# A graph layer on one core: f32 sums by node, and another order of TensorE's tick

## The diff under test

The one-hots by node become f32 (before: bf16), and the message enters the products by node whole, as f32; the two subtractions and their buffers go. The transposes of the one-hots read the upper bf16 halves. On VectorE the one-hots of octet k come before the weighing of k-3; on TensorE the order within a tick is new.

```diff
-        of_node = [bench[:, s * half:(s + 1) * half].bitcast(bf16).rearrange(...) for s in range(EH)]
+        of_node = [bench[:, 2 * s * half:2 * (s + 1) * half].rearrange("p (t n) -> p t n", n=P) for s in range(EH)]
...
-                dve.wait_ge(message_made, k + 1)
-                nc.vector.tensor_tensor(message_left[d][:, :, :], message[d][:, :, :], upper(message[d]),
-                                        ALU.subtract).then_inc(left2_made, 1)
-                dve.wait_ge(left2_made, k + 1)
-                nc.vector.tensor_tensor(message_low[d][:, :, :], message_left[d][:, :, :], upper(message_left[d]),
-                                        ALU.subtract).then_inc(low2_made, 1)
...
                 if 0 <= k - 2 < NOCT:
                     add_rows(k - 2)
+                if k < NOCT:
+                    which_node(k)
                 if 0 <= k - 3 < NOCT:
                     weigh(k - 3)
                     sum_logit(k - 3)
-                if k < NOCT:
-                    which_node(k)
-                if 0 <= k - 3 < NOCT:
                     messages(k - 3)
...
-                    last = nc.tensor.transpose(turn_bf[:, t * P:(t + 1) * P], of_node[k % EH][:, t, :], ident_bf[:, :])
+                    last = nc.tensor.transpose(turn_bf[:, t * P:(t + 1) * P], upper(of_node[k % EH][:, t, :]), ident_bf[:, :])
...
             def add_by_node(k):
                 d = k % 2
-                pe.wait_ge(low2_made, k + 1)
+                pe.wait_ge(message_made, k + 1)
                 for t in range(OCT):
-                    for i, part in enumerate((upper(message[d]), upper(message_left[d]), message_low[d])):
-                        last = nc.tensor.matmul(acc[:, bass.ds(bins_of[k][t], F)], of_node[k % EH][:, t, :], part[:, t, :],
-                                                start=False, stop=False)
+                    last = nc.tensor.matmul(acc[:, bass.ds(bins_of[k][t], F)], of_node[k % EH][:, t, :], message[d][:, t, :],
+                                            start=False, stop=False)
...
+                if 0 <= k - 2 < NOCT:
+                    a_products(k - 2)
                 if 0 <= k - 3 < NOCT:
                     second_layer(k - 3)
-                    if 0 <= k - 2 < NOCT:
-                        a_addresses(k - 2)
-                elif 0 <= k - 2 < NOCT:
-                    a_addresses(k - 2)
-                if 0 <= k - 2 < NOCT:
-                    a_products(k - 2)
-                if 0 <= k - 4 < NOCT:
-                    add_by_node(k - 4)
                 if 0 <= k - 2 < NOCT:
                     turn_z1(k - 2)
                 if 0 <= k - 1 < NOCT:
                     turn_one_hots(k - 1)
+                if 0 <= k - 4 < NOCT:
+                    add_by_node(k - 4)
+                if 0 <= k - 1 < NOCT:
                     load_bins(k - 1)
+                    a_addresses(k - 1)
```

More of the change, by code:

```diff
@@ L200, in graph_layer @@
         dst_cols = sb("dst_cols", [P, CHUNKS * TILES], u32)
-        bench = sb("bench", [P, max(NB * ntmax + 512, 9 * OCT * P // 2)])
+        bench = sb("bench", [P, max(NB * ntmax + 512, 14 * OCT * P // 2)])
         chosen = bench[:, 0:512]
@@ L232, in graph_layer @@
         half = OCT * P // 2
[L233 to L236, removed]
+        of_node = [bench[:, 2 * s * half:2 * (s + 1) * half].rearrange("p (t n) -> p t n", n=P) for s in range(EH)]
+        of_edge = [bench[:, (2 * EH + s) * half:(2 * EH + s + 1) * half].bitcast(bf16) for s in range(2)]
+        z1 = [bench[:, (2 * EH + 2 + s) * half:(2 * EH + 3 + s) * half] for s in range(2)]
         e1 = [sb(f"e1_{s}", [P, OCT * F]) for s in range(2)]
@@ L242, in graph_layer @@
         message = [sb(f"message{s}", [P, OCT, F]) for s in range(2)]
-        message_left = [sb(f"message_left{s}", [P, OCT, F]) for s in range(2)]
-        message_low = [sb(f"message_low{s}", [P, OCT, F], bf16) for s in range(2)]
         def upper(v):
-            return v.bitcast(bf16).rearrange("p t (f h) -> p t f h", h=2)[:, :, :, 1]
+            return v.bitcast(bf16).rearrange("p (f h) -> p f h", h=2)[:, :, 1]
         width = PAIRS * NP
@@ L369, in graph_layer @@
         message_made = sem("message_made")
-        left2_made = sem("left2_made")
-        low2_made = sem("low2_made")
         added = sem("added")
```

## What the kernel has to compute

```python
# 3125 nodes of 64 features, 53125 edges sorted by dst
def layer(h, edge_index, coord_diff):
    row, col = edge_index
    radial = jnp.sum(coord_diff ** 2, axis=1, keepdims=True)
    edge_in = jnp.concatenate([h[row], h[col], radial], axis=1)
    e = jax.nn.silu(edge_in @ We1 + be1)
    e = jax.nn.silu(e @ We2 + be2)
    att = jax.nn.sigmoid(e @ Wa + ba)
    e = e * att
    agg = jax.ops.segment_sum(e, row, num_segments=h.shape[0])
    node_in = jnp.concatenate([h, agg], axis=1)
    return jax.nn.silu(node_in @ Wn1 + bn1) @ Wn2 + bn2
# edge_index = stack([src, dst]); h = relu(layernorm(x)); output x + layer(h, ...)
```

## The kernel as it stood

| what | value |
|---|---|
| median of 3 runs | 715.25 us (715.22 to 722.18) |
| profiled execution | 720.78 us, span 719.0 us |
| busy: VectorE, TensorE, GpSimd, ScalarE | 500.4, 470.0, 445.5, 227.9 us |
| GpSimd scatters (L671) | 416, 428.7 us busy, 1030 ns each |
| VectorE add to rows (L1022), weighing (L1029) | 690, 686 ns each |
| ScalarE second silu (L754), first silu (L761) | 599, 688 ns each |
| TensorE busy share at 640 to 660 us | 16.30 of 20 us, granted clock 0.85 |
| chain of waits, share of the span | GpSimd L671 47%, issue 19%, TensorE 16%, VectorE 8% |

### Profiler output for the unedited kernel

How to read it: one execution, slowest core, us unless ns; L and a number is a source line. 1 busy time by engine, 2 the same in 40 slices (tenths; PEclk the granted TensorE clock), 3 DMA queues, 4 the chain that set the end, 5 groups by cost and what they waited for, 6 DMA issues and landing times.

```text
span 719.0 us, 19276 instructions
## 1 busy us (share of the span) xinstructions
PE 470.0 (65%) x6523; PEld 378.8 (53%) x6523; DVE 500.4 (70%) x1456; ACT 227.9 (32%) x430; POOL 445.5 (62%) x467
## 2 busy tenths in 40 slices
PE   0563365554117786768776868876777787767775
PEld 0423333322116665656665757765666666656654
DVE  5773566664014888867867688786898899878871
ACT  2221100001013434424433434343443444433332
POOL 5303567777777777777777777777777777700000
PEclk9999999999999899978998888899899999999978
DMA  5731758773243434343333244433344222031001
GB/s 156 252 105 38 241 189 247 219 217 72 75 124 91 90 102 100 76 113 89 96 97 89 62 120 101 96 93 109 78 105 107 85 71 70 29 90 46 2 2 45
DMA packets 65749, 75.31 MB, mean 105 GB/s; under 512 B 26172, under 2 KB 40010, under 8 KB 65647
## 3 DMA queue, kind: packets, MB, share of 16 engines
q1 hardware_dynamic: 42565, 39.42, 23.6%
q10 hardware_dynamic: 9770, 20.70, 7.9%
q0 software_dynamic: 13312, 13.87, 6.1%
HBM read 38.24 MB, written 35.70 MB: 103 GB/s over the span
## 4 chain that ended last, share of the span: by engine, by line
POOL 47%; issue 19%; PE 16%; DVE 8%; DMA 5%; ACT 2%; SPq 2%; POOLq 0%; DVEq 0%; ACTq 0%
POOL binned L671 47%; PE acc L1270 2%; PE z_ps L1261 2%; PE za_ps L1244 2%; PE za_ps L1252 2%; DMA binned<-rows,row_of 1%; PE acc L1127 1%; DMA b_table<-ab_parts 1%; DMA arena<-in_src_dram 1%; SPq L491 1%; DMA back<-binned 1%; ACT e L761 1%; DVE bench L1013 1%; PE z_ps L1259 1%; DVE bench L901 1%
## 5 line engine op out<-in xcount | busy, mean ns | idle before, releaser
L671 POOL DMA_INDIRECT binned<-rows,row_of x416 | 428.7, 1030 | 174.1 <-issue 165.2
L1202 PE MATMUL p_ps<-window,onehot 122*128 122x65 bf16 x416 | 59.0, 212 | 117.3 <-issue 55.3
L1013 DVE TENSOR_SCALAR bench<-count_bf,back 128x128 bf16<-128x128 bf16 x560 | 100.3, 265 | 32.1 <-DMA back<-binned 32.1
L747 ACT COPY rows<-p_ps 128x260 f32<-128x260 f32 x104 | 39.2, 377 | 257.9 <-DMA binned<-rows,row_of 147.3
L1202 PEld LDWEIGHTS p_ps<-window,onehot 122*128 122x128 bf16 x416 | 44.4, 108 | 131.7 <-issue 109.7
L1022 DVE TENSOR_TENSOR bench<-za_ps,back 128x512 f32<-128x512 f32 x70 | 48.3, 690 | 63.6 <-PE za_ps L1244 58.0
L1261 PE MATMUL z_ps<-we,e 128*128 128x128 f32 x560 | 91.7, 313 | 0.0
L761 ACT ACTIVATE e<-za_ps,be_col 128x512 f32<-128x512 f32 x70 | 48.1, 688 | 125.0 <-PE za_ps L1252 125.0
L1261 PEld LDWEIGHTS z_ps<-we,e 128*128 128x128 f32 x560 | 77.1, 213 | 17.9 <-issue 17.9
L1270 PE MATMUL acc<-message,bench 128*128 128x64 bf16 x560 | 69.6, 204 | 20.3 <-DVE message_low L1050 20.2
L1244 PE MATMUL za_ps<-ab_parts,bench 125*128 x1680 | 71.1, 205 | 11.5 <-issue 6.9
(11 more groups left out here) (189 smaller groups left out, 738.4 us busy)
## 6 DMA issues: line engine op xcount, KB each, us to landing
back<-binned SPq DMA_DIRECT2D x70, 260.0 KB
dst_bc<-dst_rows SPq DMA_DIRECT2D x104, 112.0 KB
binned<-rows,row_of POOLq DMA_INDIRECT x416
window<-b_table SPq DMA_DIRECT2D x104, 42.0 KB
binned<-zeros ACTq DMA_DIRECT2D x1, 3900.0 KB, 14.5
binned<-zeros ACTq DMA_DIRECT2D x1, 3380.0 KB, 13.5
binned<-zeros ACTq DMA_DIRECT2D x1, 3120.0 KB, 12.8
binned<-zeros ACTq DMA_DIRECT2D x1, 2860.0 KB
```

Of the source, the lines that this page charges most:

```text
L671: nc.gpsimd.indirect_dma_start(out=binned[g][:, :], out_offset=bass.IndirectOffsetOnAxis(ap=row_of[g][:, t:t + 1], axis=0), in_=rows[c % R ...
L1013: last = nc.vector.tensor_scalar(of_node[k % EH][:, t, :], count_bf[:, :], back[s][:, t, F:FW], None, ALU.is_equal)
L1202: nc.tensor.matmul(p_ps[:, j * FW:(j + 1) * FW], onehot[s][0:K1, edges], window[s][0:K1, HI * F:PF + 1], start=(j == 0), stop=False)
```

## On the chip

Change in run time: +19.0%.

The changed kernel takes 861.58 us (median of 4 runs, 848.96 to 868.75) beside 717.37 us for the kernel before: a ratio of 1.190, 95% interval 1.1725 to 1.2071. Two of the four executions, the profiled one among them, ran at a lower granted TensorE clock (0.839 and 0.845 beside 0.855 and 0.867) and took longer, and the ratio goes by the other two. The profiled execution took 868.75 us, span 867.0 us.

A forecast was written before the change was run, and what follows sets the result against it. GpSimd's scatters bound the kernel until 626 us, then the last bin's ticks: 0 to 5 us lost over about ten, about 2 returned by dropped subtractions and drain, perhaps 2 lost on just-in-time rows; 718 us, between 709 and 731.

The forecast's parts named there:

- f32 sums: TensorE's products by node: 8 f32 replacing 24 bf16, 1.1 us if columns bind, 2.2 if weight loads; estimated 1.6 against about 1.3.
- the sum for TensorE's tick: Last bin's ticks: 0.86 + 1.53 + 0.63 + 0.61 + 1.6 = 5.2 us plus some idle; ticks expected 5.8 to 6.3 us.
- the 1.1 us that loading the bins leaves idle: TensorE's tick: idle time at the loads of the bins, of which some was added to 5.2 us.
- GpSimd's pace: Until 626 us GpSimd's scatters, untouched by the change, set the pace; TensorE or VectorE time saved there buys nothing.
- the prediction allowed 2 us: Points where GpSimd's rows came just in time may cost 2 us more.
- a ring: New order's cycle from A products through one-hots, tanh and copy to next A products: 5.7 us plus hand-overs, no shorter than now.
- The strongest counter-case: Last bin: VectorE's freed 1.4 us shortens each tick by 0.8 us, ten ticks give 707 us; faster by over 1% 0.12.

## Looking back

### Why the prediction was wrong

It said 718 us, 709 to 731, most likely no change; the kernel took 861.58 us.

With the same loads and addresses put between products that are in the queue the kernel took 736.22 us; with the addresses made constants, 735.85 us; with the f32 sums kept and both old orders back, 715.67 us; with the new orders alone and the old bf16 sums, 917.01 us, since those shorter sums cover less of the register work.

**The step that failed** is the sum for TensorE's tick: 5.2 us of products "plus some of the 1.1 us that loading the bins leaves idle". The 1.1 us were taken from the kernel before, where the loads stood last; the addresses stood behind the second layer's products, with those in the queue, and left no more than 0.30 us before the A products in the rows of that kernel (602.17 us). The diff put the addresses at the end too, and the sum gave them no time of their own. In the last bin the tick became 6.65 us where it ran mostly at the full clock and 8.0 us on the mean (six of them from 778.59 to 826.34 us), not 5.8 to 6.3.

**The clock was left out of the same sum.** Every product was taken at the duration it had at the full clock; at the lower level the second layer's products take 2.08 us instead of 1.16. With the pause filled by five wide products the clock was 0.975 in the run, a tick of the last bin 6.83 us, and the time 794.72 us. So of the loss of 144 us (861.58 less 717.37), 67 us (861.58 less 794.72) came back with the clock, though the five products lengthen the stretch from 1.7 to 2.06 us; another 58 us (794.72 less 736.22) go with the length of the register work, filled or not, and 19 us (736.22 less 717.37) stay. This split is a reckoning: the products in the pause are work themselves, and the share of the clock may be larger. The Trainium skill, "TensorE: Matmul & The Clock Gate", section "What's actually happening", says that the throttled state is the default and activity releases it: the trace agrees, with 0.53 in the stretch behind a pause and 0.94 as the dense stretch ends. In the first 90 us of the same execution, though, the clock was 1.00 with TensorE busy for 34.4 us.

**GpSimd's pace held only while it was fed.** The prediction said that GpSimd sets the pace until 626 us, so that TensorE's time there counts for nothing. That was right of the kernel before, but it held only for ticks of about 6 us. Where the ticks of the last bin took 5.78 us (the addresses put between the products) GpSimd waited 8.0 us for rows in the whole execution, where they took 6.83 us (the pause filled with wide products) 64.4 us, and in the changed kernel 140.5 us, beside 8.9 before. Its last scatter started at 750.59 us instead of 626.18: of the 148 us between the profiled spans (867.0 and 719.0 us), 124 lie ahead of that scatter, where the prediction allowed 2 us, and 24 behind it.

**What was right.** The new order does have a ring through A products, one-hots, logit, tanh and copy, reckoned at 5.7 us plus hand-overs: where the register work was taken away or hidden, ticks were 5.78 us, with the A products waiting for that copy. The f32 sums were put at 1.6 us, between 1.1 and 2.2: they took 1.95. The f32 one-hots took 1.65 us instead of 1.49. And neither matters for the time: with the f32 one-hots and sums in the old orders the kernel took 715.67 us (ratio 0.997, 0.993 to 1.001), since the longer sums covered register work and the pause fell from 1.1 to 1.3 us to 0.44. The strongest counter-case, that the 1.4 us of VectorE's two dropped subtractions would shorten the ticks, did not come either: in the changed kernel VectorE's busy share from 400 to 500 us fell from 77% to 47%, and the ticks grew.

VectorE's new order is not the cause: with it put back the changed kernel took 848.08 us (ratio 1.178, 1.172 to 1.184), inside the interval of the whole change.

### What to carry to other kernels

Look for the instructions that the profile does not count: loads of registers and addresses from registers were free here only while the engine had queued work behind which the sequencer did them, so when an order changes, ask at each such place what is still in the queue. A wait that the profile puts down to another engine is to be held against the time when that engine had done its work. A pause of TensorE is to be priced twice, with its length and with the clock of what comes after it. A neighbour that "sets the pace" does so only up to a limit: work out how long the other engines' ticks may grow before it starves.

### What was not expected of the hardware

- Behind pauses of 1.19 and 1.40 us, in ticks of about 9.5 us, the clock lay at the lower level for most of the dense stretch: 0.53 over the 7 us behind the one, 0.51 over the 6.5 us behind the other. A busier TensorE (96.87 of 100 us from 600 to 700 us, with the wide products in the pause) ran at 1.00:

```profile
600.00:700.00 100.00, 96.87 (x1044) 72.78 (x1043) 61.39 (x175) 36.99 (x66) 46.92 (x44) 1.00 0.23 63
```

- Products put into a pause are not free where the pause is the sequencer's own work: 24 narrow ones stretched it from 1.7 to 3.0 us, five of 512 columns to 2.06.
- An f32 product by node of 64 columns is bound by its weights, as far as these rows of the kernel after tell (PEld is the loading of weights): 16 weight loads take 1.87 us at the full clock, 117 ns each, nearly what those of the second layer with 128 columns take (0.97 us for 8, 121 ns each), while 24 bf16 loads take 0.77 us, 32 ns each. The Trainium skill, "TensorE: Matmul & The Clock Gate", section "Weight-path perf modes", says that the fast weight load is on for 128 weights of a type other than FP32; these rows agree.

```profile
811.44 0.77 PEld L1232 LDWEIGHTS za_ps<-ab_parts,bench 125*128 125x128 bf16 x24 [1.26 <-issue]
...
812.58 0.97 PEld L1249 LDWEIGHTS z_ps<-we,e 128*128 128x128 f32 x8 [0.23 <-issue]
...
814.40 1.87 PEld L1257 LDWEIGHTS acc<-message,bench 128*128 128x128 f32 x16
```

- In the two runs with the new order and no long pause a scatter of GpSimd took 1063 and 1068 ns on the mean instead of 1030, 14 to 16 us over 416, and the kernel was 18 us above the one before. With the wide products in the pause it took 1058 ns, with the f32 products alone 1020, with VectorE's order put back 1012, with the orders alone 1011. With the addresses put between the products it is one scatter in a tick that is long, 1.48 us beside 0.95 to 1.08 for the three that follow, and in the tick shown it runs beside VectorE's message:

```profile
567.28 0.69 DVE L1038 SCALAR_TENSOR_TENSOR message<-att,e 128x512 f32<-128x512 f32 x1 [0.37 <-ACT att L762]
567.33 1.48 POOL L666 DMA_INDIRECT binned<-rows,row_of  x1 [0.30 <-issue]
```

What lengthens it was not tried.
